# Quarter-tile products and split norms in a one-core decoder layer: self-attention, cross-attention and a mixture of experts

## The chip, the cores and the metric

The kernel runs on one core of a Trainium2 chip. The metric is the device time of one execution in microseconds (us): 883.73 us before the change, the median of 3 runs (883.51 to 885.22). Five engines of the core matter here: PE (TensorE, the matrix engine; its weight loads are listed as PEld), DVE (VectorE), ACT (ScalarE), POOL (GpSimd) and SP (SyncE, which only issues transfers). Each takes its instructions strictly in the order in which the kernel writes them; semaphores order the engines against each other.

## What is computed

One decoder layer over 64 sequences of 64 tokens with 128 features, all in float32:

```python
x = layernorm(x + self_attn(x))            # 16 query heads of 64, one shared k and v of 64
x = layernorm(x + cross_attn(x, context))  # 16 heads of 64, context of 64 tokens x 96
x = layernorm(x + moe(x))                  # 8 experts, 2 for each token

def self_attn(x):                          # causal
    xn = layernorm(x) * g1
    q, k = l2norm(xn @ Wq.T) * 4, l2norm(k_of(xn @ Wkv.T)) * 4   # per head
    out = softmax(mask(q @ k.T)) @ v
    return layernorm(out @ Wout.T) * g2

def cross_attn(x, c):
    q, k, v = x @ Wq, c @ Wk, c @ Wv       # 16 heads each
    return softmax(q @ k.T / 8) @ v @ Wo + bo
```

## The kernel before

The 4096 tokens are 32 tiles of 128 tokens, two sequences each, held in SBUF as `X`. There are three stages, one after the other: self-attention (about 11 to 322 us of the profile), cross-attention (to about 690 us), and the experts with the final sum.

Each engine has its own hand-written program. In the self stage, `body(i, p)` of an engine lists the steps of several tiles in a fixed order: `stage_of(fn, i, p, back)` runs step `fn` for tile `i - back`, so that one pass of `body` works on tile i at one step and on earlier tiles at later steps. Tiles 0 to 7 and the last two are written out; tiles 8 to 29 run in a loop of two tiles a pass (`pipeline`).

The self stage, by step, for a tile t. PE makes q (`qkv`, L1500: two halves of three fp32r matmuls into banks 2 and 3) and k with v (L1511). ACT squares them (`squares`), DVE sums the squares of each head (`sums`, L963), POOL raises the 17 sums to the power -1/2 (`norms`, L530), DVE caps them (L970) and scales q with them (`normalise`, L976, one instruction for each half), and ACT scales k (`k_norm`). PE transposes q and k (`qk_T`, L1520, L1526), ACT copies them out (`q_T`), and PE makes the scores (`scores`, L1536 mask, L1541 products of 64x64). ACT takes the exponent (L707), DVE the row sums and their reciprocal (`softmax`, L992, L994), POOL multiplies (`weights`, L535), PE transposes (`p_T`, L1555) and ACT copies (L715). Values are one 128x128 block-diagonal matrix `VBD` with v twice, so that one matmul of 512 columns serves a sequence (`values`, L1563). The output projection is eight matmuls of 128x128 (`project`, L1571); a matmul in fp32 counts as two instructions in the profile. The next tile's input goes through `ln_in` (POOL), `ln_b` (DVE), `x_T` (PE L1498, ACT L654 and L657) and `x_lo` (DVE L956).

`qkv` of the next tile overwrites banks 2 and 3, so that its first weight load waits until `normalise` has read them.

The order of `body` before is, on PE: qkv(i), qk_T(i-1), x_T(i+1), project(i-3), p_T(i-2), scores(i-1), values(i-2). On ACT: squares(i), q_T(i-1), x_T(i+1), y_evac(i-3), p_T(i-2) twice, exp_half(i-1) twice, k_norm(i), o_T(i-2) twice, v_bd(i-1). On DVE: ln_stats(i+2), sums(i), ln_var(i+2), z_stats(i-4), y_stats(i-3), x_lo(i+1), y and z means, y_scale(i-3), normalise(i), tail_c(i-4), ln_b(i+2), v_bd(i-1), softmax(i-1). On POOL: norms(i), three powers of one number for each row, weights(i-1).

The cross stage goes two tiles at a time and is written out for all 32 tiles. In an even pass PE makes scores (`b_s`, L1662), the transposed weights of the tile before (`b_pT`, L1675), q for both tiles (`b_q`), k for both (`b_k`) and the output of an earlier tile (`b_y`, L1687). In an odd pass it makes, beside scores, weights and `b_y`, the next tiles' transposes and `b_uv`. Wv and Wo have been multiplied with each other head by head at the start (`vo_product`, L1582, `vo_split`, L928), so that `b_uv` gives value times Wo, 128 columns for each head: 4 chunks of 512 columns, three matmuls each, for each tile. ACT and DVE copy these chunks into `VBD` (`b_u`, L391), and `b_y` then sums over heads and keys at once, in matmuls of 128 rows and 64 columns, two column halves beside each other. Every four tiles PE also makes the routing of the experts, in three steps (`route_T`, `route_scores`, `route_places`) at the ends of three consecutive passes, and POOL sends rows by indirect transfers (L619).

Of the kernel before, what the change touches and what calls it, by code (L numbers as in the profile page):

```python
# [27 lines left out]
ALU = mybir.AluOpType  # L28
# [20 lines left out]
def decoder(nc, x, ctxT, g1, wqT, wkvT, woutT, g2, xwq, xwk, xwvT, xwo, bo, wrT, br, wl1, bl1, wl2, bl2, bN, out, xbuf, zbuf):  # L49
# [22 lines left out]
    NVO = HEADS * D // HW  # L72
    HVO = HEADS // NVO

    ctx = ExitStack()
    with ctx:
# [23 lines left out]
        wkv_sb = sb("wkv_sb", [P, 2 * DH])  # L100
        arena = sb("arena", [P, 4 * W + DH])
# [7 lines left out]
        early = sb("early", [P, 2 * W])  # L109
        xwvT_sb = early[:, 0:NBLK * CD].rearrange("p (a c) -> p a c", a=NBLK)  # L110
        xwo_sb = early[:, W:2 * W].rearrange("p (a d) -> p a d", a=NBLK)
        sg = early[:, W:W + W // 2].rearrange("p (b h) -> p b h", b=2)
        vo_hi, vo_lo = sb("vo_hi", [CD, NVO, HW], F32R), sb("vo_lo", [CD, NVO, HW], F32R)
# [16 lines left out]
        xs = sb("xs", [P, 2, D])  # L130
        yS = sb("yS", [P, D])
        yg = sb("yg", [P, D])
        vS = sb("vS", [P, 2, DH])
# [20 lines left out]
        r2 = sb("r2", [P, D])  # L154
# [74 lines left out]
        w_in, w_out, w_vo, w_cross, w_ffn = sem("w_in"), sem("w_out"), sem("w_vo"), sem("w_cross"), sem("w_ffn")  # L229
        staged, split, consts = sem("staged"), sem("split"), sem("consts")  # L230
        zeroed, w_ids = sem("zeroed"), sem("w_ids")
# [5 lines left out]
        for src, rows, hi, lo in ((xwq, P, xwq_hi, xwq_lo), (xwk, CD, xwk_hi, xwk_lo)):  # L237
# [3 lines left out]
        SELF_SPLITS, CROSS_SPLITS, ALL_SPLITS = 2, 6, len(slices)  # L241

        def staging(n):
# [4 lines left out]
            "stats", "rstd", "xn", "xT_ps", "xT", "xhi", "xlo", "kv", "q", "sq", "vS", "v0", "v1", "ssq", "pow",  # L248
            "cap", "qn", "kn", "knT", "kT", "qT_ps", "qT", "s", "exp", "sum", "norm", "pT_ps", "pT",
            "o", "oT", "y", "yS", "y1", "yrstd", "yn", "yr", "z1", "zrstd", "x1")}  # L250

        b = {n: sem("b_" + n) for n in (
            "vo", "vo_hi", "vo_lo", "ctx", "chi", "clo", "xs", "xT_ps", "xhi", "xlo", "q", "qT",
            "k", "kT0", "kT1", "kT2", "kT3", "u", "u0", "u1", "u2", "u3", "s", "max", "sub", "exp", "norm", "sum",
            "pT_ps", "pT", "y", "r", "rb", "z1", "zrstd", "x2")}
# [10 lines left out]
            "z0", "z1", "z2", "z3", "z4", "z5", "z6", "z7", "sum", "stats", "mean", "var", "rstd", "nb", "yo", "out")}  # L266

# [18 lines left out]
        def T_bank(g):  # L286
            return 1 if g == G - 1 else 4

        def score_bank(g):
            return 1 if g == G - 1 else 4  # L290

        def place_bank(g):
            return 1 if g == G - 1 else 4
# [77 lines left out]
        def first_x_bank(t):  # L371
            return 7 if later(t, 2) else 0

# [8 lines left out]
        def b_u(copy, eng, t, p, c):  # L382


            eng.wait_ge(b["u"], NVO * t + c + 1)
            if later(t, 2):
                eng.wait_ge(b["y"], t - 1)
            blocks, h = HVO, c // 2
            lo = (c % 2) * blocks
            for s in range(PB):  # L390
                u = copy(VBD[h * SEQ:(h + 1) * SEQ, p, s, lo:lo + blocks, :],  # L391
                         bank[CHUNK_BANK[c]][s * SEQ:(s + 1) * SEQ, :].rearrange("k (a d) -> k a d", a=blocks))
            u.then_inc(b[f"u{c}"], 1)
# [14 lines left out]
        def _(sp):  # L408
# [5 lines left out]
            for n, (src, rows, _, _) in enumerate(slices):  # L414
# [3 lines left out]
                if n == 1:  # L418
                    sp.dma_start(wout_sb[:, :, :], woutT).then_inc(w_out, 16)
                    sp.dma_start(g2_sb[:, :], g2.partition_broadcast(P)).then_inc(w_out, 16)  # L420
                    sp.dma_start(X[:, 4:T, :], x_v[:, 4:T, :]).then_inc(x_rest, 16)
# [50 lines left out]
        def _(pool):  # L472
# [10 lines left out]
            nc.gpsimd.memset(caps[:, 0:HEADS], 16.0e12).then_inc(consts, 1)  # L483
            nc.gpsimd.memset(caps[:, HEADS:HEADS + 1], 1.0e12).then_inc(consts, 1)
# [41 lines left out]
            def norms(t, p):  # L526
                pool.wait_ge(a["ssq"], t + 1)
                if later(t, 1):
                    pool.wait_ge(a["cap"], t)
                nc.gpsimd.tensor_tensor(rq[:, :], ssq[:, :], mhalf[:, 0:HEADS + 1], ALU.pow).then_inc(a["pow"], 1)  # L530
# [21 lines left out]

            def body(i, p):
                if isinstance(i, int) and i == T - 1:
                    fetch(0, 0)
                    fetch(1, 1)
                stage_of(norms, i, p, 0)
# [16 lines left out]
            def cross(i, p):  # L574
                if p == 0 and has(i + 2):
                    fetch(i + 2, 0)
                    fetch(i + 3, 1)
                g = (i - GT * 2 - 1) // GT
# [19 lines left out]
                if i == 1:  # L598
                    body(T + 3, 1)
                if (g := due(i, places_at)) is not None:  # L600
# [46 lines left out]
        def _(act):  # L647

            def x_T(t, p):
# [4 lines left out]
                nc.scalar.activation(xT[:, p, :], bank[first_x_bank(t)][:, 0:P], ACT.Copy, scale=g1_sb[:, 0:1])\  # L654
# [4 lines left out]
            def vo_round(c):  # L659
                act.wait_ge(b["vo"], c + 1)  # L660
                nc.scalar.activation(vo_hi[:, c, :], bank[4 + c][0:CD, :], ACT.Copy).then_inc(b["vo_hi"], 1)

# [1229 lines left out]
```

## Time and profile before

| | us |
|---|---|
| median of 3 runs | 883.73 |
| the profiled execution | 881.95 |
| its span | 880.2 |
| PE busy | 785.4 (89%) |
| DVE busy | 631.1 (72%) |
| ACT busy | 593.7 (67%) |
| POOL busy | 452.6 (51%) |

The profiled execution is one more run, 1.75 us outside of its span and 1.78 us below the median. PE is the busiest engine in every stage, but a busy PE is a modelled one: the listed ends of matmuls overlap the next starts. What a matmul really takes in a row of its like is the step from start to start, and that is what is used below. "Idle before" at an instruction names the instruction that released it.

### The profile page before, as it was taken

The numbers are of one execution on the slowest core, as the hardware profiler recorded it, in microseconds if no ns is written. First come the engines' busy times: TensorE is split into PE (matmuls) and PEld (weight loads), VectorE is DVE, ScalarE is ACT, GpSimd is POOL, SyncE is SP. The second block draws the span as 40 slices with busy tenths as digits, with TensorE's granted clock in tenths as the row PEclk, the third lists the DMA queues.
The fourth block names the chain that finished last, engine by engine and source line by source line (L and its number), as shares of the span: only waits on it lengthen the run. The fifth ranks groups of instructions, "written<-read, shape, count | busy, mean of one in ns | idle before, by whom it ended". The sixth has DMA issues, their size and how long they took to land.

```text
span 880.2 us, 26463 instructions
## 1 busy us (share of the span) xinstructions
PE 785.4 (89%) x9205; PEld 655.2 (74%) x9237; DVE 631.1 (72%) x1898; ACT 593.7 (67%) x1444; POOL 452.6 (51%) x440
## 2 busy tenths in 40 slices
PE   4799999999999988999999999999997867788786
PEld 3577877778787767888888888788886767677752
DVE  4877878788787757878787878787898555345525
ACT  2677878788887846777676767677766454446525
POOL 5477676767767622223535353535352555544443
PEclk9899999999999999999999999999999988989988
DMA  8499999000000000000000000000002455556636
GB/s 282 86 156 161 160 158 116 0 0 0 0 0 0 2 1 6 7 7 10 24 10 28 10 28 9 28 10 24 12 22 77 141 160 173 160 183 194 194 105 225
DMA packets 69505, 65.30 MB, mean 74 GB/s; under 512 B 5689, under 2 KB 54972, under 8 KB 69280
## 3 DMA queue, kind: packets, MB, share of 16 engines
q1 hardware_dynamic: 62592, 51.42, 28.5%
q0 software_dynamic: 4736, 10.12, 3.4%
q10 hardware_dynamic: 2080, 2.49, 0.9%
q8 instruction: 58, 0.95, 0.5%
q14 instruction: 39, 0.32, 0.1%
HBM read 35.88 MB, written 28.58 MB: 73 GB/s over the span
## 4 chain that ended last, share of the span: by engine, by line
PE 47%; issue 20%; POOL 13%; ACT 7%; DVE 6%; another core or an unknown queue 3%; DMA 2%; SPq 1%; POOLq 0%; ACTq 0%; DVEq 0%
PE bank L1687 7%; PE bank L1487 6%; POOL rq L530 5%; PE bank L1791 5%; PE bank L1489 5%; PE bank L1488 5%; POOL PR L535 3%; PE bank L1662 3%; PE bank L1675 3%; PE bank L1801 2%; ACT VBD L391 2%; PE bank L1563 2%; PE bank L1571 1%; POOL rs L544 1%
## 5 line engine op out<-in xcount | busy, mean ns | idle before, releaser
L391 ACT COPY VBD<-bank 64x512 f32<-64x512 f32 x192 | 111.2, 579 | 28.5 <-PE bank L1489 25.8
L567 POOL TENSOR_TENSOR PR<-PR,rL 128x1024 f32<-128x1024 f32 x32 | 60.9, 1902 | 115.5 <-DVE rL L1114 115.4
L627 POOL DMA_INDIRECT zbuf<-PT,KT x71 | 69.9, 984 | 72.3 <-ACT PT L889 49.6
L530 POOL TENSOR_TENSOR rq<-ssq,mhalf 128x17 f32<-128x17 f32 x32 | 99.2, 3100 | 15.0 <-DVE ssq L963 14.4
L535 POOL TENSOR_TENSOR PR<-PR,rL 128x1024 f32<-128x1024 f32 x32 | 60.9, 1904 | 82.4 <-DVE rL L994 82.4
L1417 DVE SCALAR_TENSOR_TENSOR stage<-bank,b_now,early 128x128 f32<-128x128 f32 x142 | 43.1, 345 | 62.6 <-ACT early L881 45.7
L1791 PE MATMUL bank<-xT,w_now 128*128 128x128 f32 x568 | 83.2, 293 | 2.0 <-DMA w_now<-in_wl 1.5
L881 ACT ACTIVATE early<-bank,b_now 128x128 f32<-128x128 f32 x142 | 44.4, 367 | 57.5 <-PE bank L1791 28.0
L619 POOL DMA_INDIRECT xbuf<-xg,slot x64 | 65.2, 1020 | 34.3 <-DVE xg L1283 21.8
L1791 PEld LDWEIGHTS bank<-xT,w_now 128*128 128x128 f32 x568 | 74.5, 204 | 3.7 <-issue 3.2
L797 ACT ACTIVATE PT<-bank 128x512 f32<-128x512 f32 x64 | 38.3, 600 | 43.1 <-PE bank L1675 41.4
L1687 PE MATMUL bank<-VBD,PT 128*64 128x128 f32 x1024 | 64.5, 280 | 2.9 <-ACT PT L797 2.9
L1687 PEld LDWEIGHTS bank<-VBD,PT 128*64 128x64 f32 x1024 | 56.6, 139 | 11.5 <-ACT PT L797 9.4
L1101 DVE TENSOR_REDUCE mx<-bank 128x8 f32<-128x512 f32 x64 | 43.7, 684 | 29.6 <-PE bank L1662 29.4
L1571 PE MATMUL bank<-arena 128*128 128x128 f32 x512 | 62.8, 275 | 1.3 <-ACT arena L723 0.7
L1563 PE MATMUL bank<-PT,VBD 128*128 128x512 f32 x128 | 63.4, 618 | 0.0
L1571 PEld LDWEIGHTS bank<-arena 128*128 128x128 f32 x512 | 59.8, 192 | 2.3 <-ACT arena L723 1.6
L1487 PE MATMUL bank<-vo_lo,cT_hi 96*128 96x512 f32 x128 | 54.9, 429 | 2.3 <-DVE VBD L391 1.5
L572 POOL TENSOR_TENSOR rs<-ve,mhalf 128x1 f32<-128x1 f32 x32 | 18.0, 563 | 71.4 <-DVE ve L1129 71.0
L707 ACT ACTIVATE PR<-bank 128x512 f32<-128x512 f32 x64 | 34.8, 595 | 28.8 <-PE bank L1541 28.8
L1801 PE MATMUL bank<-wl_sb,stage 128*128 x284 | 47.6, 294 | 5.2 <-DVE y_sum L1407 3.9
L1781 PE MATMUL bank<-ident,KT 128*128 128x128 f32 x71 | 21.0, 296 | 33.7 <-ACT xT L873 27.1
(243 smaller groups left out, 2338.2 us busy)
## 6 DMA issues: line engine op xcount, KB each, us to landing
w_now<-in_wl SPq DMA_DIRECT2D x71, 256.0 KB
xbuf<-blank SPq DMA_DIRECT2D x1, 17160.0 KB
KT<-xbuf SPq DMA_DIRECT2D x71, 65.0 KB
VBD<-zbuf SPq DMA_DIRECT2D x4, 512.0 KB, 5.0
out<-X SPq DMA_DIRECT2D x8, 256.0 KB, 2.3
cT<-in_ctxT ACTq DMA_DIRECT2D x16, 96.0 KB, 1.9
zbuf<-PT,KT POOLq DMA_INDIRECT x71
wl_sb<-in_wl POOLq DMA_DIRECT2D x1, 1024.0 KB, 9.4
```

Source lines behind the costliest of these rows:

```text
L391: u = copy(VBD[h * SEQ:(h + 1) * SEQ, p, s, lo:lo + blocks, :], bank[CHUNK_BANK[c]][s * SEQ:(s + 1) * SEQ, :].rearrange("k (a d) -> k a d" ...
L530: nc.gpsimd.tensor_tensor(rq[:, :], ssq[:, :], mhalf[:, 0:HEADS + 1], ALU.pow).then_inc(a["pow"], 1)
L535: nc.gpsimd.tensor_tensor(v, v, rL[:, p, :].unsqueeze(2).broadcast_to([P, HEADS, SEQ]), ALU.mult)\
L567: nc.gpsimd.tensor_tensor(v, v, rL[:, p, :].unsqueeze(2).broadcast_to([P, HEADS, SEQ]), ALU.mult)\
L619: nc.gpsimd.indirect_dma_start(out=xbuf, out_offset=at, in_=xg[:, k, tt, :], in_offset=None)\
L627: nc.gpsimd.indirect_dma_start(out=zbuf, out_offset=at, in_=yb[:, t % YB, :], in_offset=None, bounds_check=K2 * TOK - 1, oob_is_err=False) ...
L1487: M(out_, l_hi, r_lo, start=True, stop=False)
L1563: M(bank[4 + s][:, :], VBD[:, p, s, 0, :], PT[:, s * HW:(s + 1) * HW], start=True, stop=True)\
L1571: m = M(bank[0][:, 0:D], OT[:, k, :], wout_sb[:, k, :], start=(k == 0), stop=(k == NBLK - 1))
L1687: m = M(bank[bk][s * SEQ:(s + 1) * SEQ, 0:D], PT[:, k * P + s * SEQ:k * P + (s + 1) * SEQ], VBD[:, p, s, k, :], start=(k == 0), stop=(k == ...
L1791: m = M(bank[2 + q % 2][:, c * P:(c + 1) * P], w_now[:, q, c * P:(c + 1) * P], xT[:, q % 2, :], start=True, stop=True)
L1801: m = M(bank[6 + q % 2][:, 0:D], gT[:, q % 2, c * P:(c + 1) * P], wl2_sb[:, bass.ds(e, 1), c, :].rearrange("h n d -> h (n d)"), start=(c = ...
```

## The change

Self-attention: v is made directly in the orientation in which it is used, by four more small matmuls of 128 rows and 64 columns (no `VBD`); the mask, the values and the projection become products of quarter tiles (64 rows, 64 columns), four independent ones after each other; the projection now gives two partial sums in two banks, which DVE adds (`y_take`). The sums, the powers and the caps of the norms come in two pieces, one of 9 heads (with k) and one of 8, and k with v are made between the two halves of q. The order of the steps changes: `x_T` follows `p_T` on PE and on ACT, `ln_b` and `tail_c` move to the front of DVE's body, one pass later than before, `sums` comes first.

Cross-attention: Wv and Wo are no longer multiplied beforehand. Values are 64 columns a head (`b_v`: two chunks for each tile instead of four), a new step `b_o` multiplies them with the weights in quarter tiles, ACT copies the result (`b_oT`), and `b_y` projects it in quarter tiles into two banks. POOL adds the bias `bo` to `X` early (`add_bo`). The instructions on PE per tile, as the profile counts them, are: `b_v` 6 instead of 12, `b_o` 64 (new), `b_y` 64 instead of 32.

```diff
 # self stage, norms and normalise
-                V.tensor_reduce(ssq[:, :], wide[:, :].rearrange("q (h d) -> q h d", d=DH), AX.X, ALU.add)
+                for c in range(2):
+                    dve.wait_ge(a["sq"], 3 * t + 2 + c)
+                    V.tensor_reduce(ssq[:, HALF[c]], wide[:, WIDE[c]]...)
-                nc.gpsimd.tensor_tensor(rq[:, :], ssq[:, :], mhalf[:, 0:HEADS + 1], ALU.pow)
+                for c in range(2):
+                    nc.gpsimd.tensor_tensor(rq[:, HALF[c]], ssq[:, HALF[c]], mhalf[:, HALF[c]], ALU.pow)
 # self stage, PE
-                M(bank[1][:, 0:2 * DH], xT[:, p, :], wkv_sb[:, :], start=True, stop=True)
+                M(bank[1][:, 0:DH], xT[:, p, :], wkv_sb[:, 0:DH], start=True, stop=True)
+                for s in range(PB):
+                    for h in range(2):
+                        m = M(bank[1][h * DH:(h + 1) * DH, (1 + s) * DH:(2 + s) * DH], xT[:, p, s * SEQ:(s + 1) * SEQ],
+                              wkv_sb[:, DH:2 * DH], start=True, stop=True)
-                M(bank[4 + s][:, :], VBD[:, p, s, 0, :], PT[:, s * HW:(s + 1) * HW], start=True, stop=True)
+                for s in range(PB):
+                    for h in range(2):
+                        m = M(bank[4 + h][half * DH:(half + 1) * DH, :], vS[r, p, s, :], PT[r, s * HW:(s + 1) * HW], ...)
-                    m = M(bank[0][:, 0:D], OT[:, k, :], wout_sb[:, k, :], start=(k == 0), stop=(k == NBLK - 1))
+                    M(bank[0][0:SEQ, 0:D], OT[lo, k, even], wout_sb[lo, k, :], **g)
+                    m0 = M(bank[0][SEQ:P, 0:D], OT[lo, k, odd], wout_swap[lo, k, :], **g)
+                    M(bank[1][0:SEQ, 2 * D:3 * D], OT[hi, k, odd], wout_sb[hi, k, :], **g)
+                    m1 = M(bank[1][SEQ:P, 2 * D:3 * D], OT[hi, k, even], wout_swap[hi, k, :], **g)
 # PE body
                 stage_of(qk_T, i, p, 1)
-                stage_of(x_T, i, p, -1)
                 stage_of(project, i, p, 3)
                 stage_of(lambda t, q: p_T(t, q, 0), i, p, 2)
                 stage_of(lambda t, q: p_T(t, q, 1), i, p, 2)
+                stage_of(x_T, i, p, -1)
                 stage_of(scores, i, p, 1)
 # DVE body, as it is after the change
+                stage_of(sums, i, p, 0)
                 stage_of(ln_stats, i, p, -2)
+                stage_of(ln_b, i, p, -1)
+                stage_of(tail_c, i, p, 5)
                 stage_of(ln_var, i, p, -2)
                 stage_of(z_stats, i, p, 4)
+                stage_of(y_take, i, p, 3)
...
                 stage_of(x_lo, i, p, -1)
                 stage_of(y_mean, i, p, 3)
                 stage_of(y_scale, i, p, 3)
                 stage_of(normalise, i, p, 0)
                 stage_of(softmax, i, p, 1)
 # cross stage, PE
-                three(bank[CHUNK_BANK[c]][:, :], cT_hi[:, p, :], cT_lo[:, p, :], vo_hi[:, c, :], vo_lo[:, c, :])
+                three(bank[CHUNK_BANK[c]][:, :], cT_hi[:, p, :], cT_lo[:, p, :], xwv_hi[:, cols], xwv_lo[:, cols])
+            def b_o(t, p):
+                pe.wait_ge(b["pT"], 2 * (t + 1))
+                for k in range(NBLK):
+                    for h in range(2):
+                        for s in range(PB):
+                            m = M(bank[4 + h][half * DH:(half + 1) * DH, k * SEQ:(k + 1) * SEQ], VBD[r, p, s, k, 0:DH],
+                                  PT[r, k * P + s * SEQ:k * P + (s + 1) * SEQ], start=True, stop=True)
+            def b_y(t, p):
+                for h in range(2):
+                    pe.wait_ge(b[f"oT{h}"], t + 1)
+                for k in range(NBLK):
+                    M(bank[1][0:SEQ, 0:D], OT[lo, k, even], xwo_sb[lo, k, :], **g)
+                    m0 = M(bank[1][SEQ:P, 0:D], OT[lo, k, odd], xwo_swap[lo, k, :], **g)
+                    M(bank[4][0:SEQ, 0:D], OT[hi, k, odd], xwo_sb[hi, k, :], **g)
+                    m1 = M(bank[4][SEQ:P, 0:D], OT[hi, k, even], xwo_swap[hi, k, :], **g)
```

In the cross stage's PE order, an even pass becomes b_s, b_pT, q (two chunks), b_pT, q (two chunks), b_o, k (four chunks), b_y. An odd pass becomes b_s, b_pT, the next tiles' transposes, v (one chunk), b_pT, v (two chunks), b_o, v (one chunk), b_y. At the start, `vo_product` and its rounding go, and Wv is split into high and low parts like the other weights, in two more slices (`split_slice`) with their loads.

## Rows read from the trace of the kernel before

**Rows 1.** Stretches: length, busy us of PE, PEld, DVE, ACT, POOL; clock, DMA, GB/s.
```profile
110.00:290.00 180.00, 177.99 (x2210) 140.71 (x2230) 144.13 (x438) 147.07 (x377) 129.29 (x100) 1.00 0.27 34
340.00:640.00 300.00, 287.46 (x3966) 249.56 (x3959) 240.77 (x629) 213.94 (x430) 118.64 (x128) 1.00 0.05 15
```

**Rows 2.** Timeline of PE, one loop period: start, us, instruction, [idle before <- releaser].
```profile
223.04 0.61 PE L1487 MATMUL bank<-wq_lo,xT_hi 128*128 128x512 f32 x1
223.49 0.40 PE L1488 MATMUL bank<-wq_hi,xT_lo 128*128 128x512 f32 x1
223.72 0.39 PE L1489 MATMUL bank<-wq_hi,xT_hi 128*128 128x512 f32 x1
...
224.88 1.04 PE L1520 MATMUL bank<-ident,arena 128*128 128x128 f32 x8
...
225.97 1.95 PE L1571 MATMUL bank<-arena 128*128 128x128 f32 x16
227.96 1.09 PE L1555 MATMUL bank<-ident,PR 128*128 128x128 f32 x8
...
229.42 1.16 PE L1541 MATMUL bank<-kT,QT 64*64 64x64 f32 x64
230.51 1.98 PE L1563 MATMUL bank<-PT,VBD 128*128 128x512 f32 x4
232.12 0.61 PE L1487 MATMUL bank<-wq_lo,xT_hi 128*128 128x512 f32 x1
```

**Rows 3.** Timeline of POOL in the same period.
```profile
226.00 1.90 POOL L535 TENSOR_TENSOR PR<-PR,rL 128x1024 f32<-128x1024 f32 x1 [2.51 <-DVE rL L994]
227.86 3.17 POOL L530 TENSOR_TENSOR rq<-ssq,mhalf 128x17 f32<-128x17 f32 x1
```

**Rows 4.** Timeline of DVE in the same period.
```profile
228.66 0.29 DVE L956 TENSOR_TENSOR xT_lo<-xT,xT_hi 128x128 fp32r<-128x128 f32 x1
...
229.24 0.34 DVE L1009 SCALAR_TENSOR_TENSOR yg<-yS,mv,g_sb 128x128 f32<-128x128 f32 x1
231.06 0.18 DVE L970 TENSOR_TENSOR rinv<-rq,caps 128x17 f32<-128x17 f32 x1 [1.48 <-POOL rq L530]
231.37 1.29 DVE L976 TENSOR_TENSOR arena<-bank,rinv 128x512 f32<-128x512 f32 x2
```

**Rows 5.** Timeline of PE in the cross stage: an odd pass, an even one.
```profile
369.85 1.16 PE L1662 MATMUL bank<-KT,QT 64*64 64x64 f32 x64
379.90 1.16 PE L1662 MATMUL bank<-KT,QT 64*64 64x64 f32 x64
386.95 0.36 PE L1487 MATMUL bank<-cT_lo,xwk_hi 96*128 96x256 f32 x1 [0.54 <-ACT QT L784]
388.55 1.97 PE L1687 MATMUL bank<-VBD,PT 128*64 128x128 f32 x32
391.03 1.16 PE L1662 MATMUL bank<-KT,QT 64*64 64x64 f32 x64
```

**Rows 6.** Groups of POOL by form: count | busy us, mean ns | idle before.
```profile
L643 POOL TENSOR_TENSOR frs<-fve,mhalf 128x4 f32<-128x4 f32 x8 | 8.1, 1012 | 13.9 <-DVE fve L1467 13.9
```

**Rows 7.** Timeline of ACT in the self period of Rows 2.
```profile
227.15 0.37 ACT L654 ACTIVATE xT<-bank,g_sb 128x128 f32<-128x128 f32 x1
227.55 0.31 ACT L657 ACTIVATE xT_hi<-xT 128x128 fp32r<-128x128 f32 x1
...
228.71 1.09 ACT L715 ACTIVATE PT<-bank 128x512 f32<-128x512 f32 x2 [0.48 <-PE bank L1555]
```

**Rows 8.** Timeline of DVE at the start: rounding of the product of Wv and Wo.
```profile
21.34 2.47 DVE L928 TENSOR_TENSOR vo_lo<-bank,vo_hi 96x512 fp32r<-96x512 f32 x4
```

**Rows 9.** Timeline of PE: scores of a cross pass that runs while rows are sent.
```profile
524.29 0.92 PE L1662 MATMUL bank<-KT,QT 64*64 64x64 f32 x41
525.61 0.36 PE L1662 MATMUL bank<-KT,QT 64*64 64x64 f32 x6 [0.40 <-issue]
526.37 0.51 PE L1662 MATMUL bank<-KT,QT 64*64 64x64 f32 x17 [0.40 <-issue]
```

**Rows 10.** DMA queues, 340 to 640 us: packets, MB, share of 16 engines.
```profile
q8 instruction: 33, 0.54, 0.7%
```

More of the change, by code:

```diff
@@ L380, in b_k, with b_v, b_oT @@
                 .then_inc(b[f"kT{c}"], 1)
[L382 to L393, printed above, removed]
+        def b_v(copy, eng, t, c):
+            p, h = c // 2, c % 2
+            eng.wait_ge(b["v"], 2 * t + c + 1)
+            if later(t + p, 2):
+                eng.wait_ge(b["o"], 2 * (t + p - 1))
+            for n in range(PB):
+                v = copy(VBD[h * SEQ:(h + 1) * SEQ, p, n, :, 0:DH],
+                         bank[CHUNK_BANK[c]][n * SEQ:(n + 1) * SEQ, :].rearrange("k (a d) -> k a d", a=NBLK))
+            v.then_inc(b[f"v{c}"], 1)
+        def b_oT(copy, eng, t, h):
+            eng.wait_ge(b["o"], 2 * t + h + 1)
+            if later(t, 1):
+                eng.wait_ge(b["y"], 2 * t)
+            copy(OT[:, :, h * SEQ:(h + 1) * SEQ], bank[4 + h][:, :].rearrange("d (a q) -> d a q", a=NBLK))\
+                .then_inc(b[f"oT{h}"], 1)
         def has(t):
@@ L800, in cross @@
                 pair = p == 0 and has(i)
+                fresh = p == 1 and has(i)
                 if pair:
@@ L812, in cross @@
                     b_q(i, 1)
-                if p == 1 and has(i):
-                    b_u(nc.scalar.copy, act, i - 1, 0, 0)
                 stage_of(lambda t, q: b_pT(t, q, 1), i, p, 2)
                 stage_of(lambda t, q: b_exp(t, q, 1), i, p, 1)
+                if pair:
+                    b_q(i, 2)
+                    b_q(i, 3)
+                for h in range(2):
+                    stage_of(lambda t, q: b_oT(nc.scalar.copy, act, t, h), i, p, 2)
                 if p == 1 and has(i + 1):
@@ L1603, in body @@
                 stage_of(lambda t, q: p_T(t, q, 1), i, p, 2)
+                stage_of(x_T, i, p, -1)
                 stage_of(scores, i, p, 1)
[L1605 to L1606 removed]
+                stage_of(values, i, p, 2)
             pipeline(pe, body, A_FIRST, T - 1)
@@ L1668, in b_pT @@
                 pe.wait_ge(b["norm"], t + 1)
-                if later(t, 1):
-                    pe.wait_ge(b["pT"], 2 * t)
+                if c == 0 and later(t, 1):
+                    pe.wait_ge(b["r"], t)
                 if c == 1 and has(t + 1):
@@ L1730, in cross @@
                     slot_tile(-1, -1 % JB)
-                if p == 0 and has(i):
+                pair = p == 0 and has(i)
+                fresh = p == 1 and has(i)
+                if pair:
                     b_q(i, 0)
@@ L1763, in cross @@
                     project(T - 2, 0)
-                    for c in range(2):
-                        values(T - 1, 1, c)
+                    values(T - 1, 1)
                     project(T - 1, 1)
-            pe.wait_ge(a["kn"], T)
+            pe.wait_ge(a["kvS"], T)
+            pe.wait_ge(a["yS"], T - 3)
             bx_T(0, 0)
```

420 lines of the change are left out of this document (213 added, 207 removed).

## The prediction

> **What bounds the kernel now.** I read the stages first: PE is busy for 178 of 180 us in the self loop and for 287 of 300 us in the cross stage [rows 1]. So PE's order is read next, one period at a time. In the self loop the first q matmul comes at 223.04 and again at 232.12 [rows 2]: a period of 9.08 us, in which PE has almost no gap. But PE is not alone in it. POOL waits 2.51 us for DVE's reciprocal, multiplies the weights, then takes 3.17 us for the 17 powers [rows 3]; DVE waits 1.48 us for the powers, and only then caps, scales q and goes on to the row sums [rows 4]. That closes a ring: powers 3.2, DVE from 231.06 to the next multiplication (226.00 + 9.08 = 235.08) 4.02, multiplication 1.86, in all 9.08 us. This ring sets the period. PE alone needs about 8.8: its only pause is from the end of the projection (16 starts 0.112 apart from 225.97, so 227.76) to the transposed weights at 227.96, 0.2 to 0.3.
>
> A pair of cross passes takes 391.03 - 369.85 = 21.18 us [rows 5], of which 0.45 is a routing step and some 0.8 a gap in which PE waits for ACT's copy of q (386.95). The rest is PE's work. With all routing and some stalls the pair averages 22.4.
>
> **Prices.** Three fp32r matmuls of 512 columns step by 0.235 (223.49 to 223.72), and the first, whose load is gated by the scaled q, costs 0.45 up to the second. A transpose steps by 0.109 (ten from 224.88 to 225.97). 64 quarter-tile scores take 1.16 less one matmul's modelled 0.22, that is 0.94, and the next kind starts 1.09 after them: 0.15 goes to the change of shape [rows 2]. I take 0.15 for each change between full, column and quarter shapes (bounds 0 and 0.3). The 32 column-tiled matmuls, two beside each other, take 1.97 - 0.27 = 1.70 [rows 5], 0.109 a slot; four beside each other should take the same slot (the scores do run four at once: 0.94 / 16 = 0.058 a slot of 64 columns), or at worst go two at a time.
>
> **The self stage.** PE per tile. Values: four instructions of 0.43 (1.98 less the modelled 0.6, over three steps) become eight in two slots, -0.85. Mask: two in a row become four at once, -0.2. Projection: 16 x 0.112 = 1.79 becomes 64 / 4 x 0.109 = 1.75, plus two changes of shape, +0.3. The new v: eight instructions in four slots of 0.058, 0.23, plus two changes, +0.53. Sum -0.2: PE's own work falls only to 8.6.
>
> The powers: one takes what four show nearby, 1.01, and 17 take 3.17 [rows 3, 6]; on the line between them nine take 1.84 and eight 1.68. The pieces cost POOL 0.35 more, but DVE now has only the second half (cap 0.31, scaling 0.69) and the softmax (1.5) behind them, since tail_c, ln_b and the copies of v are gone from there. The old ring becomes 3.5 + 2.5 + 1.95 = 8.0. So neither PE nor the ring would hold 9.08.
>
> What holds it is x_T, which the change moves behind p_T on PE and on ACT, while on DVE x_lo of the next tile still stands ahead of normalise, whose first half gates PE's next q. That is a ring of queues, counted from the first load of q:
> - PE: q half 0.45 + 2 x 0.235 = 0.92; k 0.22; v 0.53; q half 0.71; nine transposes 0.98; projection 2.05; p_T 0.87. p_T begins at 5.41.
> - ACT: the first copy of p_T begins 0.75 after p_T does, the second 0.49 later, x_T's copy 0.49 after that, at 7.14; from its start to the end of the rounded copy it is 0.71 [rows 7]: 7.85.
> - DVE: x_lo starts at 7.90; the y steps behind it reach yg 0.58 later (228.66 to 229.24) and free DVE after 0.25: 8.73; cap to scaling 0.31, scaling 0.69 [rows 4]: 9.73. PE's load starts 0.05 later.
>
> The period becomes 9.7 (9.2 if changes of shape are free, 10.2 at twice the price), against 9.08: +0.62 for each tile in which all steps run. Some 27 of 32: +17 us (bounds +3 and +30). PE then idles for about 1 us a period. POOL's powers are done by 7.5 in it, DVE's y_take by 6.1: they have slack, and so have ACT's copies of the output. In the loop 696 instructions of PE (174 with their loads, two tiles) replace 448.
>
> At the start the rounding of Wv Wo (2.47 on DVE [rows 8], with PE's next tile behind it) goes, and the first three tiles, which run one after another, wait 1.3 less for the powers. Two more slices of weights to be split, each with its load, take back about 3: together -3 (-6 to +1). Three more loads of Wout and three of Wo lie beside the first tiles; they cost up to 1 if X arrives late.
>
> **The cross stage**, per pair of tiles. Twelve of 24 value matmuls of 512 columns go: -2.82. Two runs of b_o come, as long as the scores with their changes: 2 x 1.25 = +2.5. b_y has the same slots, 1.75, and needs no change of shape towards the scores behind it in most passes: -0.3. The 0.8 gap for q's copy is filled by b_o: -0.75. New is the wait of b_y for ACT's copies of b_o's result: 0.3 until the first begins, 0.49 and 0.6, of which in the odd pass only one chunk of v (0.7) and a change lie beside: +0.55; behind it stand the next scores. In the even pass four chunks of k (2.8) cover it; without them it would cost 1.4. The sixth term is the supply of instructions. A run of 64 small matmuls that followed an unfinished wait took 2.5 instead of 1.09 [rows 9]. b_y and the scores behind it are now 128 such matmuls in a row after a wait: +0.4 a pair (0 to 1.4). Sum -0.4 a pair, -6 us for 16 pairs (-16 with no supply cost and half of the wait, +10 with 1.4). DVE and ACT lose copies of values and gain b_oT; POOL gains two additions of 0.4 a pair: off the path, as ACT is idle for 86 of the 300 us of this stage, 6 in a pair, and POOL for more [rows 1]. Routing banks move, with waits for copies that are done a microsecond before. The experts stay as they are.
>
> A floor weighed against the rows: these 64 scores step by 0.94 / 63 = 0.015 us. The Trainium skill (TensorE: Matmul & The Clock Gate, "Wait — 56ns, not 53.3ns?") says that starts never come closer than about 25 ns. The trace disagrees with it for runs fed in time; by the page b_o would cost 0.66 more a tile and the forecast would be 21 us higher.
>
> **Sum.** 881.95 (the profiled execution) + 17 - 3 - 6 = 889.95; the median stands 1.78 above that execution, so 891.7, rounded to 892.
>
> **Rivals.**
> 1. *Cross pays for all.* If scores behind b_y are fed in time and the copies of b_o hide better, a pair falls by 1.25 and the stage by 20 us. With the self ring at its middle price, 9.5 (+11), it is 881.95 + 11 - 4 - 20 + 1.8 = 871. It beats the old time from the point at which a pair gains 0.9. For it: ACT has idle time in each pair; against it: [rows 9].
> 2. *x_T's ring does not bind*, because the changes of shape cost nothing and ACT takes x_T's copy without standing behind p_T's: then PE's 8.6 sets the period, 27 x 0.45 = -12, and the whole is 883.7 - 12 - 3 - 4 = 865. Against it: DVE and ACT are strictly in order, and 0.7 us of the ring would have to vanish to reach even 9.08.
> 3. *Instructions come late.* The cross stage takes 33 fetches for 7925 matmuls and loads, one for 240 [rows 1, 10]; a loop pass before is 448, under two fetches, after it 2.9. In 110 to 290 us the queue shows no fetch at all, so that the loop stays on the chip. If the longer one does not, each of ten jumps back waits for at least one fetch of 1.0 us (0.7% of 16 x 300 us, over 33) and up to three: 10 to 30 us more. The same with the 1.4 a pair in the cross stage gives +16. Together 902 to 925, middle 908. The Trainium skill (Runtime: NRT & Kernel Launch, "Instruction fetch mechanics") says that a jump to a target outside of a window of two pages has to wait for a fetch; no run here has yet had a loop of that length.
> 4. *The change does not do what it says:* quarter tiles run two at a time, so that the projection takes 3.5 instead of 1.75: +1.75 in the ring, 940. The scores speak against it; 2 in 100.
>
> **Chances.** Forecast 0.56 (883 to 900, in which 0.09 lies within 0.2% of the old time), rival 1 0.17, rival 2 0.11, rival 3 0.14, rival 4 0.02. 0.2%, about 1.8 us, is what a measurement can tell from no change here. Rival 1 gives 0.03 to the same. So faster 0.26, same 0.12, slower 0.62. The range of 8 in 10 leaves out rival 2's lower part and the upper half of rivals 3 and 4: 867 to 908. The forecast's own range is 883 to 900.
>
> **What would show it.** In the profile after: the first q matmul of the loop every 9.7 us, its load released by DVE's scaling, and in DVE's rows x_lo's wait for ACT's rounded copy as the longest of the period, ahead of the powers. POOL's powers 1.8 and 1.7. Quarter-tile projection 1.75 from first to last start. In the cross stage a pair near 20.8 without routing, b_y's load waiting some 0.5 for ACT's copy in odd passes, and gaps inside of the scores behind b_y. I am wrong if the period is under 9.1, if DVE waits for powers instead, if fetches show up inside of the loop, or if the pair falls below 20.

## The result and the profile after

The changed kernel takes 963.85 us (median of 9 runs, 951.26 to 966.52) where the kernel before takes 883.7 in the same comparison (median of 10): 1.087 of the time before, with a 95% interval of 1.082 to 1.092. The forecast was slower, at 892, with a range up to 908; the change costs 80 us, ten times the 8 of the forecast. The profiled execution has a span of 962.3 us.

The head of its page (busy times are to be read against the table ahead of the prediction; PE and PEclk give the busy share and the granted clock in 40 equal slices, in tenths; q8 is the instruction queue, with its packets and MB):

```profile
PE 796.9 (83%) x14069; PEld 665.0 (69%) x14069; DVE 612.1 (64%) x1897; ACT 569.5 (59%) x1376; POOL 476.9 (50%) x505
...
PE   3877689889898978998989888888888677768885
...
PEclk9889899999999998998989898989999798989998
...
q8 instruction: 86, 1.41, 0.6%
```

PE has half as many instructions again (14069 matmuls, not 9205), yet its busy time has grown by only 11.5 us of the 82. So the time has gone into gaps of PE. PE's row shows them in two places: in its first six digits (3 8 7 7 6 8, where the kernel before stands at 9 from the third on), and from the middle on, where the clock row also falls below 9 again and again (in the kernel before it stands at 9 from the third digit up to the experts). The instruction queue has fetched 86 times.

Three marks cut the span: the first scores of the last tile in self-attention, the same in cross-attention, and the end. They are read from PE's timeline.

| kernel | self, up to its last scores | cross, from there to its last scores | from there to the end |
|---|---|---|---|
| before | 311.0 | 361.1 | 208.0 |
| after | 345.0 | 397.9 | 219.3 |
| difference | +34.0 | +36.8 | +11.3 |

**Self-attention, the loop.** PE's timeline over one period of the changed kernel (for the kernel before: [rows 2]):

```profile
200.74 0.27 PE L1549 MATMUL bank<-ident,kn 128*128 128x128 f32 x1
200.95 0.32 PE L1610 MATMUL bank<-arena 64*64 64x128 f32 x1
...
202.66 0.27 PE L1613 MATMUL bank<-wout_swap,arena 64*64 64x128 f32 x1
202.85 1.09 PE L1581 MATMUL bank<-ident,PR 128*128 128x128 f32 x8
203.78 0.27 PE L1508 MATMUL bank<-ident,xn 128*128 128x128 f32 x1
...
204.23 1.10 PE L1567 MATMUL bank<-kT,QT 64*64 64x64 f32 x64
205.16 1.03 PE L1593 MATMUL bank<-PT,vS 64*64 64x512 f32 x8
207.09 0.50 PE L1497 MATMUL bank<-wq_lo,xT_hi 128*128 128x512 f32 x1 [0.90 <-DVE arena L988]
```

and DVE's in the same period (before: [rows 4]):

```profile
205.39 0.29 DVE L968 TENSOR_TENSOR xT_lo<-xT,xT_hi 128x128 fp32r<-128x128 f32 x1 [1.34 <-ACT xT_hi L680]
...
205.88 0.34 DVE L1019 SCALAR_TENSOR_TENSOR yg<-yS,mv,g_sb 128x128 f32<-128x128 f32 x1
206.14 0.16 DVE L985 TENSOR_TENSOR rinv<-rq,caps 128x9 f32<-128x9 f32 x1
206.34 0.69 DVE L988 TENSOR_TENSOR arena<-bank,rinv 128x512 f32<-128x512 f32 x1
```

This is the forecast ring, link by link. x_lo waits 1.34 us for ACT's rounded copy, normalise stands behind it, and PE's next q waits 0.90 for normalise; the wait of 1.34 is DVE's longest in the period. The quarter-tile projection takes 1.71 from first to last start. The period alternates between 9.40 and 9.45 us, in place of 9.08. That is 0.35 a tile, and 7 us from the ninth tile's scores to the last (215.9 us, with 208.6 before), not the 17 of the forecast. In the longer loop no instruction is fetched: from 140 to 315 us q8 is not among the DMA queues that the view lists.

**Self-attention, the tiles ahead of the loop.** Here lie the other 27 us. The ninth tile's scores come at 129.2 us; in the kernel before they come at 102.4. PE's timeline there:

```profile
66.12 1.23 PE L1539 MATMUL bank<-ident,arena 128*128 128x128 f32 x5 [3.35 <-issue]
...
85.54 1.65 PE L1581 MATMUL bank<-ident,PR 128*128 128x128 f32 x7 [2.90 <-issue]
...
104.79 0.37 PE L1567 MATMUL bank<-kT,QT 64*64 64x64 f32 x2 [6.23 <-issue]
...
116.34 1.08 PE L1567 MATMUL bank<-kT,QT 64*64 64x64 f32 x57 [1.55 <-issue]
...
125.48 0.32 PE L1610 MATMUL bank<-arena 64*64 64x128 f32 x1 [2.75 <-issue]
```

These gaps wait for no semaphore ("issue"), stand in the middle of runs of like matmuls, and lie 119 to 124 matmuls apart, or twice that: 248 instructions with their loads, about one 16 KB packet of the instruction queue. The gaps between 60 and 130 us add up to 18.6 us, and the clock is at 0.83 in the stretches of 60 to 80 and 100 to 120 us. The DMA view, from 60 to 130 us, says what else runs:

```profile
GB/s 126 196 167 160 159 158 157 167 165 153 160 158 141 166 129 126 215 168 151 162 132 168 134 189 129 130 201 168 134 154 162 166 169 162 165 170 160 167 163 163
...
q1 hardware_dynamic: 21189, 11.02, 127.5%
q8 instruction: 7, 0.11, 0.8%
```

The q1 traffic is the fill of the experts' buffer (`xbuf<-blank`, 17 MB, 121 us to landing), and beside it only one fetch comes for each 10 us. A tile now needs 348 instructions, 1.4 fetches; before it needed 224, 0.9.

**Cross-attention.** While no routing runs, two passes take 19.69 us (scores at 384.7 and 404.4) where the kernel before takes 20.58 (349.3 and 369.9). From the first routing step on, four tiles take 51.25 in place of 44.85. PE's timeline at the start of the pass behind a routing step:

```profile
484.86 1.06 PE L1750 MATMUL bank<-wr_sb,fT 128*128 128x8 f32 x8
485.84 1.16 PE L1688 MATMUL bank<-KT,QT 64*64 64x64 f32 x64
489.42 1.09 PE L1701 MATMUL bank<-ident,PR 128*128 128x128 f32 x4 [2.42 <-DVE r L1129]
...
504.25 0.63 PE L1701 MATMUL bank<-ident,PR 128*128 128x128 f32 x4 [1.00 <-DVE r L1129]
```

DVE meanwhile:

```profile
486.20 0.19 DVE L1210 TENSOR_TENSOR sc<-bank,br_sb 128x32 f32<-128x32 f32 x1 [2.08 <-PE bank L1750]
...
488.87 0.17 DVE L1254 TENSOR_TENSOR before<-before,here 128x8 bf16<-128x8 bf16 x1
488.98 0.29 DVE L1129 TENSOR_TENSOR r<-bank,X 128x128 f32<-128x128 f32 x1
```

and the view by stretches for the pause and for what follows it (length, busy us of PE, PEld, DVE, ACT, POOL, then the granted clock as a share of 2.4 GHz, DMA share and GB/s):

```profile
486.90:489.40 2.50, 0.10 (x8) 0.01 (x1) 2.26 (x20) 0.63 (x3) 1.15 (x3) 0.75 0.02 5
489.40:493.80 4.40, 4.38 (x21) 4.40 (x22) 3.97 (x11) 2.31 (x4) 0.21 (x1) 0.50 0.00 0
```

The projection b_y now writes bank 4 too, and the next tile's transposed weights (b_pT, L1701) go to bank 4. So b_pT waits until DVE has read it (`r`, L1129). In DVE's order that reading stands at the head of the next pass, behind the 2.8 us of routing work at the end of this one. PE pauses for 2.4 us, behind the places step for 1.0, and after the long pause the clock stands at half, 1.2 GHz, through the next transposes and products of q, for 4.4 us and more. The kernel before shows full clock through its four tiles:

```profile
446.90:491.70 44.80, 42.70 (x582) 36.86 (x581) 35.89 (x97) 31.92 (x65) 19.66 (x22) 1.00 0.06 19
```

What b_pT waited for over the whole run (us, times):

```profile
  DVE r L1129: 25.3, 14
  DVE PR L1113: 6.6, 8
```

**The end.** The 11 us come from the two last tiles of cross-attention, which run among the first experts: from the last scores to the first regular expert tile it takes 28.2 us in place of 16.25, at a mean clock of 0.76 in place of 0.89.

```profile
747.32 0.86 PE L1701 MATMUL bank<-ident,PR 128*128 128x128 f32 x4 [3.21 <-DVE r L1129]
...
750.90 1.98 PE L1714 MATMUL bank<-PT,VBD 64*64 64x64 f32 x64 [0.75 <-ACT PT L816]
...
761.66 1.07 PE L1701 MATMUL bank<-ident,PR 128*128 128x128 f32 x8 [1.39 <-DVE r L1129]
763.53 0.91 PE L1714 MATMUL bank<-PT,VBD 64*64 64x64 f32 x44 [0.80 <-ACT PT L816]
```

There is no product of q or k left there to cover b_o's and b_y's waits. This reading is from the trace alone; no run shows it. The waits for bank 4 (3.21 and 1.39) are not the cause by themselves: in all_split below, where the reading stands earlier, the same stretch still takes 27.7 us, at a clock of 0.73. The end as a whole also varies by itself, from 203.1 to 208.5 us in the kernels with the old cross-attention and from 213.1 to 220.4 in those with the new.

### The profile page after: what moved, and what is told of

Its sections match the earlier page's. It is cut to its first block, busy times and chain, and to the rows that moved or that the text cites. A ratio compares the mean times of both kernels' runs of the same rounds, so it can differ in the third digit from the quotient of the medians.

```text
span 962.3 us, 36349 instructions
## 1 busy us (share of the span) xinstructions
PE 796.9 (83%) x14069; PEld 665.0 (69%) x14069; DVE 612.1 (64%) x1897; ACT 569.5 (59%) x1376; POOL 476.9 (50%) x505
## 4 chain that ended last, share of the span: by engine, by line
PE 48%; DVE 6%; issue 5%; ACT 2%; DMA 1%; another core or an unknown queue 1%; POOL 1%; SPq 0%; DVEq 0%; ACTq 0%; POOLq 0%
PE bank L1840 8%; PE bank L1497 5%; PE bank L1730 5%; PE bank L1498 5%; PE bank L1499 5%; PE bank L1701 4%; PE bank L1714 4%; PE bank L1850 3%; PE bank L1688 3%; PE bank L1731 1%; PE bank L1830 1%; PE bank L1750 1%; PE bank L1890 1%; PE bank L1891 1%
## 5 line engine op out<-in xcount | busy, mean ns | idle before, releaser
L541 POOL TENSOR_TENSOR rq<-ssq,mhalf 128x9 f32<-128x9 f32 x64 | 109.7, 1733 | 13.2 <-DVE ssq L976 13.2
L1427 DVE SCALAR_TENSOR_TENSOR stage<-bank,b_now,sg 128x128 f32<-128x128 f32 x142 | 43.1, 345 | 69.1 <-ACT sg L900 40.0
L1701 PE MATMUL bank<-ident,PR 128*128 128x128 f32 x256 | 46.9, 314 | 36.2 <-DVE r L1129 25.3
L900 ACT ACTIVATE sg<-bank,b_now 128x128 f32<-128x128 f32 x142 | 44.5, 367 | 54.6 <-PE bank L1840 45.8
L1730 PE MATMUL bank<-xwo_sb,arena 64*64 64x128 f32 x512 | 66.4, 280 | 8.5 <-issue 6.1
L1730 PEld LDWEIGHTS bank<-xwo_sb,arena 64*64 64x64 f32 x512 | 57.7, 138 | 18.1 <-ACT arena L399 13.4
L1733 PE MATMUL bank<-xwo_swap,arena 64*64 64x128 f32 x512 | 68.2, 282 | 1.8 <-issue 1.8
L1610 PE MATMUL bank<-arena 64*64 64x128 f32 x512 | 64.9, 277 | 5.2 <-issue 2.8
L1731 PE MATMUL bank<-xwo_swap,arena 64*64 64x128 f32 x512 | 68.2, 281 | 0.3 <-issue 0.3
L1732 PE MATMUL bank<-xwo_sb,arena 64*64 64x128 f32 x512 | 68.3, 282 | 0.0
L1611 PE MATMUL bank<-wout_swap,arena 64*64 64x128 f32 x512 | 65.1, 277 | 1.3 <-issue 1.3
L1613 PE MATMUL bank<-wout_swap,arena 64*64 64x128 f32 x512 | 65.1, 277 | 0.1
L1612 PE MATMUL bank<-arena 64*64 64x128 f32 x512 | 65.1, 277 | 0.0
L1610 PEld LDWEIGHTS bank<-arena 64*64 64x64 f32 x512 | 56.4, 135 | 11.7 <-issue 9.6
L1701 PEld LDWEIGHTS bank<-ident,PR 128*128 128x128 f32 x256 | 31.7, 157 | 46.4 <-issue 42.2
```

The costliest lines, as they stand in the source:

```text
L541: nc.gpsimd.tensor_tensor(rq[:, HALF[c]], ssq[:, HALF[c]], mhalf[:, HALF[c]], ALU.pow)\
L1610: M(bank[0][0:SEQ, 0:D], OT[lo, k, even], wout_sb[lo, k, :], **g)
L1611: m0 = M(bank[0][SEQ:P, 0:D], OT[lo, k, odd], wout_swap[lo, k, :], **g)
L1612: M(bank[1][0:SEQ, 2 * D:3 * D], OT[hi, k, odd], wout_sb[hi, k, :], **g)
L1613: m1 = M(bank[1][SEQ:P, 2 * D:3 * D], OT[hi, k, even], wout_swap[hi, k, :], **g)
L1701: m = nc.tensor.transpose(bank[4 + c][:, k * P:(k + 1) * P], PR[:, p, blk * P:(blk + 1) * P], ident[:, :])
```

## The experiments

All ratios are against the kernel before, run on the same chip beside them (medians of 879.7 to 883.7). So totals are compared by their ratios, and stages by the traces. The three stages of each kernel, as above:

| kernel | self | cross | end | ratio (95% interval) |
|---|---|---|---|---|
| before | 311.0 | 361.1 | 208.0 | 1 |
| after | 345.0 | 397.9 | 219.3 | 1.087 (1.082 to 1.092) |
| r_early | 344.7 | 374.6 | 215.5 | 1.065 (1.062 to 1.067) |
| fill_late | 321.3 | 395.1 | 216.3 | 1.065 (1.062 to 1.067) |
| before_fill_late | 309.7 | 361.8 | 204.6 | 0.999 (0.997 to 1.002) |
| half_first | 325.3 | 392.7 | 219.5 | 1.067 (1.063 to 1.071) |
| self_only | 358.2 | 361.4 | 204.3 | 1.053 (1.049 to 1.056) |
| cross_only | 311.5 | 394.3 | 213.1 | 1.049 (1.047 to 1.051) |
| all_three | 295.8 | 381.1 | 218.9 | 1.016 (1.012 to 1.019) |
| one_pow | 310.4 | 383.2 | 215.5 | 1.033 (1.030 to 1.037) |
| best | 294.5 | 360.9 | 208.5 | 0.979 (0.976 to 0.982) |
| route_split | 346.7 | 351.9 | 220.4 | 1.039 (1.035 to 1.044) |
| best_split | 292.8 | 369.0 | 203.1 | 0.988 (0.986 to 0.990) |
| all_split | 293.9 | 350.4 | 219.6 | 0.978 (0.973 to 0.983) |

**r_early: DVE reads the projection ahead of its routing work.** `routes(i)` is true for a pass that ends with the scores or the places step; tile i - 2 of such a pass is the tile i - 3 of the next.

```diff
 # DVE, cross(i, p)
-                stage_of(b_add_y, i, p, 3)
+                if not routes(i - 1):
+                    stage_of(b_add_y, i, p, 3)
...
+                if routes(i):
+                    stage_of(b_add_y, i, p, 2)
                 if (g := due(i, scores_at)) is not None:
                     score_add(g)
```

> The changed kernel, with one step moved on DVE: in a pass that ends with routing work, the two additions that read the projection's banks (b_add_y) run ahead of that routing work, not behind it. Theory: the transposed weights b_pT wait for DVE to read bank 4, which b_y now fills too; DVE gets there only after 2.8 us (scores) or 1.3 us (places) of routing work, and each long gap also takes PE's clock down to half for some 4 us. Then four tiles fall from 51.2 us to 45 to 46, the whole by 30 to 40: 924 to 934 us. Rival: the stage is slow because of its many small matmuls and their instruction supply; then four tiles stay at 49 or more, and the whole is over 950.

It takes 935.81, just over its range: 1.065 in place of 1.087, 20 us less by the ratios, 23.3 of the cross stage by the traces. Four tiles take 47.38, not 45 to 46, and the clock is whole:

```profile
480.69:528.07 47.38, 42.59 (x942) 36.85 (x942) 33.03 (x94) 29.91 (x61) 21.30 (x26) 1.00 0.06 18
```

So the wait and the clock are settled, and there is a second cost behind them.

**fill_late and its control, before_fill_late.**

```diff
 # SP, in the changed kernel and in the kernel before
+            sp.wait_ge(a["s"], 20)
             sp.dma_start(xbuf.rearrange("(p a) d -> p a d", p=P),
                          blank[:, :]...).then_inc(w_ids, 16)
```

> The changed kernel, with the 17 MB fill of the expert buffer started only when ten tiles have their scores. Theory: in the tiles written out ahead of the loop PE runs dry every 248 instructions, because each instruction fetch stands behind the fill's packets (one fetch for each 9.6 us, but a tile needs 1.4 of them). Without the fill the last scores of self-attention come some 25 us earlier (345 to 320) and the whole takes 935 to 945. Rival: a fetch takes that long anyhow, or the loads of weights are what delays it; then 960 or more.

> The kernel before with the same later fill, as a control. Theory: there a tile needs 0.93 of a fetch, so that one fetch in 9.6 us is just enough; the time stays within 2 us of 883.7. Rival: the fill slows the start by its own traffic, not by way of the fetches; then this kernel gains 5 us or more as well.

The changed kernel takes 935.56, in its range, and its self stage is 23.7 us shorter; scores follow each other at 9.4 to 10.1 us from the first tile on, and the gaps without a releaser are gone. Its instruction queue, from 50 to 105 us:

```profile
q8 instruction: 8, 0.13, 1.1%
```

Eight fetches in 55 us, one for 6.9, which is what 1.4 for each tile of 9.5 us asks for. The kernel before gains nothing that can be measured. So the fill costs by way of the fetches, and only the kernel that needs more than one in 10 us pays. During the fill's new place, in the loop, nothing needs fetching.

**half_first: the first half of normalise ahead of x_lo.**

```diff
 # DVE, body
+                stage_of(lambda t, q: normalise(t, q, (0,)), i, p, 0)
                 stage_of(x_lo, i, p, -1)
                 stage_of(y_mean, i, p, 3)
                 stage_of(y_scale, i, p, 3)
-                stage_of(normalise, i, p, 0)
+                stage_of(lambda t, q: normalise(t, q, (1,)), i, p, 0)
```

> The changed kernel, with the first half of normalise (cap and scaling of q's first bank) ahead of x_lo in DVE's order. Theory: the loop period of 9.45 us is the ring over x_T, ACT's rounded copy, x_lo and normalise, at whose end PE's next q waits 0.9 us. With normalise off that ring the period falls to 8.6 to 8.8, PE's own work, and the whole by 14 to 20: 944 to 950. Rival: the powers (ready 7.5 us into the period) or the exponents bind next; then the period stays at 9.2 or more and the gain is below 6 us.

It takes 939.64, under its range; by the ratios (1.067 for 1.087) the gain is 18 us, of the 14 to 20 expected, and the self stage is 19.7 shorter. The loop's period falls to 8.49, and PE has no pause left:

```profile
155.00:290.00 135.00, 135.00 (x2780) 105.85 (x2780) 120.42 (x367) 110.28 (x288) 109.19 (x96) 1.00 0.03 4
```

The ring over x_T was what held the period, and below it PE's own work does.

**self_only and cross_only: each part of the change alone.** The first is the kernel before with the self stage of the change, the second the kernel before with its cross stage.

> The self-attention part of the change alone: the old cross-attention, with Wv and Wo multiplied beforehand. Theory: the last scores of self-attention come at 345 us as with the whole change (311 before), by late instruction fetches (about 26) and the x_T ring (0.37 a tile); from there on all is as before. So 34 us more than before: 909 to 919. Rival: the cost sits in cross-attention, and the self part as such costs nothing or pays; then 878 to 888.

> The cross-attention part of the change alone, with the old self-attention. Theory: the last scores of self-attention stay at 311 to 314 us, the cross stage (from there to its own last scores) takes 398 instead of 361, by the wait for DVE's routing work and the lower clock, and the two last tiles among the experts 11 more: 925 to 938. Rival: the cross part pays when it does not follow a late self-attention; then 890 or less.

self_only takes 928.33, over its range, and loses 47 us in self-attention, more than the 34 of the whole change. Its tiles ahead of the loop take up to 16.3 us each; the fill runs beside them, with 8 fetches in the 90 us from 60 to 150. Why this costs 13 us more than in the whole change stays open. cross_only takes 923.96, 1 us under its range: its self stage is that of the kernel before, its cross stage 33 us longer, its end 5. So each part loses alone, and each in its own stage.

**all_three, one_pow.** all_three has the three edits above together. one_pow is the same with one instruction of 17 powers:

```diff
 # POOL, norms
                 for c in range(2):
                     pool.wait_ge(a["ssq"], 2 * t + c + 1)
...
-                    nc.gpsimd.tensor_tensor(rq[:, HALF[c]], ssq[:, HALF[c]], mhalf[:, HALF[c]], ALU.pow).then_inc(a["pow"], 1)
+                nc.gpsimd.tensor_tensor(rq[:, :], ssq[:, :], mhalf[:, 0:HEADS + 1], ALU.pow).then_inc(a["pow"], 2)
```

> The whole change, with three edits of order: DVE's two additions ahead of routing work, the fill of the expert buffer later, and the first half of normalise ahead of x_lo. If the three causes are separate, the gains add up: 964 - 28 - 28 - 24 = 884; half_first gains 8 more in the tiles ahead of the loop, which can now run at 8.5 as well. 882 to 895. Rival: they hide each other, and one of the gains is lost: 905 or more.

> As all_three, but the powers of the norms in one piece of 17 numbers again (the sums still in two). Two pieces take 3.42 us on POOL, one takes 3.17 but starts 0.7 later and is ready at about the same time as the second piece. Theory: DVE's first half of normalise then starts 1 us later, but there is about that much slack ahead of PE's next q, so that the period stays at 8.5 to 8.6 and the whole within 3 us of all_three. Rival: the two pieces are what keeps the period short; then 9 us or more a tile, and 12 us more.

all_three takes 898.07, 3 us over its range. By the ratios the gains add up: 1.087 less 0.022, 0.022 and 0.020 is 1.023, and it has 1.016. By the stages, self-attention has all of it (295.8), the cross stage not quite (381.1, where r_early alone has 374.6): in two of its later passes PE waits 2.8 and 2.6 us for `b_max`, in place of 1.5, and the half clock is back behind them; why just there stays open. one_pow takes 911.25, 13 us more than all_three, so that its rival holds (12 more): its period is 8.9, against 8.49, just under the rival's 9.

```profile
201.91 0.17 DVE L985 TENSOR_TENSOR rinv<-rq,caps 128x9 f32<-128x9 f32 x1 [0.49 <-POOL rq L542]
...
202.72 0.28 DVE L968 TENSOR_TENSOR xT_lo<-xT,xT_hi 128x128 fp32r<-128x128 f32 x1
```

DVE waits half a microsecond for the powers, x_lo stands behind, and PE waits for x_lo. So the powers in two pieces are worth 0.4 us a tile, but only once x_T no longer holds the loop.

**best: the self part with the fill and the half moved, the old cross part.**

> The self-attention part of the change alone (old cross-attention), with the later fill and the first half of normalise ahead of x_lo. Theory: self-attention runs at PE's own 8.5 us a tile from the third tile on, so that its last scores come at 293 to 297 us, 15 to 18 ahead of the kernel before; the rest is as before: 863 to 870, or 0.975 to 0.985 of the time before. Rival: what is gained there is waited for later; then 878 or more.

It takes 864.9, 0.979 of the time before, inside of its range. Self-attention ends 16.5 us earlier, and the rest is unchanged. No run gives the kernel before the same move by itself; in [rows 4] its normalise waits 1.48 us for the powers with x_lo already done, so that x_lo was not what held it there.

**route_split, best_split, all_split: the rest of the routing work.** route_split adds to r_early, best_split to best, all_split to all_three. The steps that read PSUM stay; the others move behind the second `b_max` of the next pass, and ACT's exponent follows. In all_split, two chunks of values, not one, also stand ahead of the second b_pT in an odd pass.

```diff
 # DVE, cross(i, p)
                 stage_of(lambda t, q: b_max(t, q, 1), i, p, 1)
+                if (g := due(i - 1, scores_at)) is not None:
+                    score_rest(g)
+                if i <= T and (g := due(i - 1, places_at)) is not None:
+                    where_rest(g)
...
                 if (g := due(i, scores_at)) is not None:
                     score_add(g)
-                    score_shift(g)
-                    score_top(g)
-                    pick_which(g)
-                    pick_mask(g)
-                    pick_count(g)
...
```

> As r_early, and of DVE's routing work only the steps that read PSUM stay at the end of a pass (score_add, where_sum); the rest runs in the next pass, behind the second b_max, and ACT's exponent for it one pass later. Theory: the 1.3 us (odd pass) and 1.8 us (even pass) that PE still loses ahead of the second b_pT after routing work are b_max's place behind it on DVE; each falls by about 1, four tiles from 47.4 to 45 to 46, the whole to 920 to 930. Rival: what is left is the supply of instructions inside b_s and b_y (2.3 us in four tiles), and the waits only move; then 933 or more.

> The kernel best with the same split of the routing work in the old cross-attention. The even pass after routing there loses 1.2 us ahead of the second b_pT, others 0.4. Theory: about 0.8 to 1.2 us for four tiles go: 856 to 861. Rival: the gap is ACT's copies or supply, and nothing is gained: 863 to 867.

> The kernel all_three with the split of the routing work and two chunks of values, not one, ahead of the second b_pT in an odd pass. Theory: with DVE's routing work out of PE's way the new cross-attention takes 44 to 45.5 us for four tiles and no clock is lost: 880 to 888. Then its two last tiles, 11 us longer than with the old one, and the supply of instructions still keep it at about the time of the kernel before. Rival: the reordering gives under 3 us of 898.

route_split takes 918.15, 1.039 where r_early has 1.065, and gains more than expected: four tiles now take 43.10.

```profile
480.10:523.20 43.10, 41.63 (x942) 36.58 (x941) 32.96 (x93) 29.52 (x61) 21.38 (x26) 1.00 0.07 20
```

That is 1.7 us below the kernel before. The theory that DVE's routing work was what stood in PE's way holds; that instructions were all that was left falls. all_split takes 864.13, 16 us under its range and 0.978 of the time before. Its cross stage, 350.4, is 1.5 below route_split's, so the two chunks add little. In best_split neither theory held: it takes 870.3, 0.988, and the old cross stage gets longer (369.0, with best at 360.9). The wait ahead of the second b_pT goes (from 2.58 for the q chunk and its wait to 1.50), but others come in front of k, of b_y and of the scores (0.55, 1.09 and 0.72).

all_split and best cannot be told apart by their intervals: the change as a whole pays some 2% once its waits are moved, and so does its self part alone. The cross part then gains 10.7 us in its stage (350.4, with 361.1 before) and loses about as much at the end (219.6, with 208.0).

## Why the prediction was wrong

The direction was right, the size was not, and the direction was luck in the main: with the ring's term at the 7 us that it measured, the prediction's own sum is 881.95 + 7 - 3 - 6 + 1.78 = 881.7, no change. Of the 80 us, 64 lie in two places that the sum had at nothing: DVE's routing work in PE's way, first of all by the second bank of b_y and with the clock behind it (37 in the cross stage), and the fetches ahead of the loop (27); 11 more lie in the two last tiles. The steps, in its own terms:

- **The x_T ring** (9.7 forecast). Right in mechanism; measured 9.43, and shown by half_first. PE reaches p_T 5.22 after the first q of the period, not 5.41, and the way from x_lo to the scaling's end is 1.64, not 1.83.
- **PE's own work** (8.6). half_first runs at 8.49 with PE busy all the time.
- **"Some 27 of 32: +17 us".** Mis-sized: 7 us, from the ninth tile on. The tiles ahead of it were held by something else.
- **Instructions that come late** stood as rival 3, with the right resource and the wrong place. The term priced the loop's jump back, where there is no fetch, and the 64 small matmuls of the cross stage. The step that failed is that the tiles ahead of the loop were left out: 1.4 fetches a tile against one in 10 us beside the fill. The trace of before held a hint: from 60 to 110 us it has five fetches, one in 10 us, which is just what its 0.9 a tile asked for, so that nothing was to spare. fill_late takes away 24 us of the 34 in this stage.
- **The cross stage, -0.4 a pair.** "Routing banks move, with waits for copies that are done a microsecond before" and "b_y ... needs no change of shape" priced b_y's second bank at nothing. This is the step that failed most. I listed which engine's copies free the banks, but not what stands in front of them in DVE's order. r_early takes back 23 of 37 us there, route_split 23 more, so that the stage ends 9 us under the kernel before, near the forecast's 6. The terms for PE's work and ACT's copies were right: without routing a pair gains 0.9, where the terms other than the supply sum to 0.8, and b_y in the odd pass starts 0.5 later behind v than in the even pass behind k. By its own sign the prediction is wrong here ("if the pair falls below 20"): a pair without routing takes 19.69, and the loss came with the routing.
- **The clock** was not in the sum. Each of the seven pauses above 2 us between 360 and 700 us was followed by some us at 1.2 GHz. That is not so everywhere: in half_first a pause of 2.29 ahead of the same transposes (417.67) was followed by 1.00. In all_split the same stretch, from the first b_pT to b_o, takes 3.80 us:

```profile
513.48 0.66 PE L1719 MATMUL bank<-ident,PR 128*128 128x128 f32 x4
515.39 0.60 PE L1719 MATMUL bank<-ident,PR 128*128 128x128 f32 x4
517.28 0.93 PE L1732 MATMUL bank<-PT,VBD 64*64 64x64 f32 x48
```

  In the changed kernel it is 489.42 to 495.80, 6.38. So this pause of 2.4 cost about as much again behind it.
- **Supply inside b_y and the scores** (+0.4 a pair). In r_early, four tiles have 1.5 us of gaps in b_y and 0.8 in the scores, where four tiles before had 1.6 in the scores. That is some 0.3 a pair: about right.
- **The start** (-3): the third tile's scores come 2.1 earlier.
- **The two last tiles** had no term: 11 us, of a cause that stays open.
- **Quarter tiles two at a time** (rival 4): not so, 1.71 for the projection.

The floor of 25 ns between starts that the prediction weighed: four quarter-tile matmuls of the projection start within 0.02 us of each other (200.95, 0.95, 0.96 and 0.97), and b_o's 64 in 0.94, as the scores before. The Trainium skill (TensorE: Matmul & The Clock Gate, "Wait — 56ns, not 53.3ns?") has them no closer than 25 ns, and the trace disagrees. Of a loop of 696 instructions, nearly three of the 16 KB packets, the profile shows no fetch at the jump back. The Trainium skill (Runtime: NRT & Kernel Launch, "Instruction fetch mechanics") has a jump out of a window of two pages wait for one; the trace disagrees. The Trainium skill (Runtime: NRT & Kernel Launch, "Instruction fetch mechanics") calls the cost of crossing a 16 KB block mostly hidden. Beside the fill, with up to 6.23 us at one such block, the trace disagrees as well; with fill_late, it agrees.

## What to carry to other kernels

When a change lets a step write one more PSUM bank, look up who reads that bank and what stands in front of the reading in that engine's order, not only how long the reading takes. Count instructions for each stage against the fetches that the stage can have: a stage with a large transfer beside it supplies fewer, and a loop that is on the chip needs none, so move large fills there. A change that loses may hold a gain: with a few steps moved, the same arithmetic went from 1.087 to 0.978 of the time before.

## What the hardware showed beyond the forecast

- Beside a fill that moved some 160 GB/s, instruction fetches of 16 KB came one in about 10 us. Without it they came as asked, one in 6.9 us.
- A pause of PE of 2.4 us was followed by half clock (0.50 for 4.4 us, PE busy for 4.38 of them), a pause of 2.29 in half_first was not (1.00). With the pauses gone the granted clock stayed at 1.00 through the same passes.
- Eight value products in quarter tiles, 512 columns each, took 0.96 us up to the next step (173.09 to 174.05 in half_first); the four full ones before took 1.61 [rows 2]: they do run four beside each other.
